# Two adapter layers on one core: x taken by halves of its features, and the LoRA A matrices turned once for all slots and dealt by GpSimd

## The chip, the cores and the metric

One core of one Trainium2 chip runs the whole kernel. The metric is device time in microseconds (us); the kernel before has a median of 157.22 us over 3 runs (156.8 to 157.28). The engines are TensorE (PE, with its weight loads as PEld), VectorE (DVE), ScalarE (ACT), GpSimd (POOL) and SyncE (SP), which issues most of the DMAs.

## The reference

x is 64 sequences of 32 tokens of 512 features, in float32. Each sequence b has one adapter id (0 to 15) and one LoRA slot (0 to 23, out of 32).

```python
x = x + einsum('bsi,boi->bso', x, weight[ids])                  # 16 matrices of 512x512
A, Bm = lora_As[slots], lora_Bs[slots]                          # 512x16 and 16x512 of each slot
x = x + einsum('bti,oi->bto', x, W) + b \
      + 2.0 * einsum('btr,bro->bto', einsum('bti,bir->btr', x, A), Bm)
```

So there is a first layer with a matrix of its own for each adapter, and a second with one shared matrix W, a bias, and a low-rank term of rank 16 for each sequence. Both have a residual. The first layer is computed in float32, the second as sums of float32r products of a high and a low part.

## The kernel before, in words

**The plan.** DVE and PE work out from the ids, in some 20 small instructions, how many sequences each adapter has, and rank the 64 sequences so that those of one adapter are neighbours and the commonest adapter comes first. The result is `table` (row of each rank, LoRA slot of each rank, adapter of each visit, and so on), which engines read into registers (`load_values`, `value_load`). `s_plan` counts the steps; `table_ready` says that all is there.

**x.** SP loads x in nine pieces (L216) into slots 3 to 6 of the ring `w_raw`, which has NW = 7 slots of 1 MB for matrices. PE turns the 16 tiles of 128 tokens (`turn_x`, L439, four 128x128 transposes each) into PSUM, in five banks in turn; ACT (L343) and, for tiles 9, 11, 13 and 15, DVE (L655) copy them to `x_all`, features on the partitions. Only when all 16 tiles are there (`raw_ready`) do ACT (L347) and DVE (L659) copy the 32 columns of each rank to its place in `xx` (`own_rank`), in groups of four ranks by turns. Matmuls on a constant tile (`keep_warm`, L432) stand between the turns.

**The first layer** goes in 16 windows, one for each visit of an adapter. Window v takes CAPS[v] sequences (8, 7, 6, 6, 5, 5, 5, then 4 each) of 32 columns; for each of four blocks of outputs (ob) PE runs four matmuls over the features (c), each as two instructions (L495). The residual is in the matrix: GpSimd adds the identity to each matrix when it has landed (`add_identity`, L292), and PE waits for it (`w_diag`). The result goes from PSUM back to `xx`, output blocks 0 and 1 by ACT (L352), 2 and 3 by DVE (L664); the next window's blocks wait for these (`x1_by_act`, `x1_by_dve`), since windows write over columns of their neighbours.

**The second layer** runs two windows behind (LAG = 2), by pairs g of tiles of 128 tokens. ACT (L360) and DVE (L668) split the columns of a pair into high and low parts (`own`). On even v PE runs `lora_h(g)` (L516) and `base` of one tile (12 matmuls, L505 to L507); on odd v `adapted` (L524, L525), `base`, `adapted`. Between `lora_h` and `adapted` lies a chain on DVE and ACT: `own_h`, `split_h`. W itself is split once by ACT (L339) and DVE (L650).

**LoRA A.** For each pair SP fetches the A rows of its eight sequences with eight DMAs of 32 KB (`lora_a_in`, L243); in the last block of each odd window PE turns them (`turn_a`, L479, four transposes), and ACT (L366) and DVE (L673) split them into `a_parts`. LoRA B rows are fetched by GpSimd's indirect DMAs (L301), and outputs are stored by the same means (L307), the last two tiles by SP and ACT.

**Orders.** Every engine's order is written out by hand and kept by semaphores; an engine works its own list strictly in that order. SP's list after x: adapter 0 in two halves of its output columns (L230, L231), adapter 1, W (`w1`), adapter 2, A rows of pair 0, adapters 3 and 4, bias, and so on; a slot is loaded again when its window is through. GpSimd's list begins with the identities of adapters 0 and 1; only then come the first two fetches of B.

## Time and profile before

| | |
|---|---|
| median of 3 runs | 157.22 us |
| the profiled execution, its own time | 156.54 us |
| its span in the profile | 154.4 us |
| PE busy | 147.6 us (96%), 964 matmul instructions |
| DVE, POOL, ACT busy | 83.1, 56.8, 54.8 us |
| DMA | 33.26 MB, 214 GB/s over the span |
| chain that ended last | PE 87%, DVE 6%, DMA 2% |

The span is what the profiler saw of the engines; the execution's own time has 2.14 us around it. Shares of busy time are means over stages that differ: PE's share is high in nearly all of them, the DMA engines are full for the first 58 us only.

### The profile page before, as it was taken

How to read it: one execution, taken by the hardware profiler on the slowest of the kernel's cores; microseconds unless marked ns; L12 is line 12 of the kernel's file. 1: busy time of each engine (PE TensorE's matmuls, PEld its weight loads, DVE VectorE, ACT ScalarE, POOL GpSimd, SP SyncE). 2: the span in 40 equal slices, each digit the busy share in tenths (PEclk: the TensorE clock that was granted, in tenths of full speed). 3: DMA queues.
4: the chain of work that ended last, by engine and by line, in shares of the span. 5: the costliest groups of instructions: out<-in, count | busy, mean ns of one | idle time of the engine just before them, and what ended most of it. 6: DMA issues, size and time to landing. Idle time of an engine off the chain costs nothing.

```text
span 154.4 us, 3036 instructions
## 1 busy us (share of the span) xinstructions
PE 147.6 (96%) x964; PEld 134.1 (87%) x964; DVE 83.1 (54%) x163; ACT 54.8 (35%) x127; POOL 56.8 (37%) x53
## 2 busy tenths in 40 slices
PE   6999799999999999999999999999999999999990
PEld 5599589999898989899989998999898989898770
DVE  0753702784834467443854585468447644736831
ACT  3177611742362316503460346204400630434300
POOL 2000148436502680248304831583258126300500
PEclk9999999999999999999999999999999999999999
DMA  4999999999999997184918581332134202500322
GB/s 101 378 393 379 393 405 340 372 406 327 377 335 372 418 310 289 55 331 129 370 35 347 171 332 41 102 111 97 36 102 136 72 28 82 162 4 0 136 70 68
DMA packets 10767, 33.26 MB, mean 215 GB/s; under 512 B 2112, under 2 KB 3328, under 8 KB 8704
## 3 DMA queue, kind: packets, MB, share of 16 engines
q1 hardware_dynamic: 8016, 24.74, 45.7%
q0 software_dynamic: 2400, 7.87, 14.0%
q10 hardware_dynamic: 336, 0.46, 1.1%
q8 instruction: 8, 0.13, 0.4%
q14 instruction: 7, 0.06, 0.1%
HBM read 28.87 MB, written 4.19 MB: 214 GB/s over the span
## 4 chain that ended last, share of the span: by engine, by line
PE 87%; DVE 6%; DMA 2%; issue 2%; ACT 1%; DVEq 0%; ACTq 0%
PE PA L495 44%; PE PB L505 8%; PE PB L506 8%; PE PB L507 8%; PE PB L516 4%; PE PA L439 4%; PE PB L479 2%; DMA mt<-meta 2%; PE PB L525 2%; PE PB L524 2%; DVE o_tok L702 1%; PE PB L432 1%; PE PB L439 1%; ACT own L360 1%; PE PA L505 1%
## 5 line engine op out<-in xcount | busy, mean ns | idle before, releaser
L495 PE MATMUL PA<-xx,w_raw 128*128 x512 | 72.2, 298 | 1.1 <-DVE xx L659 1.1
L495 PEld LDWEIGHTS PA<-xx,w_raw 128*128 128x128 f32 x512 | 69.8, 191 | 3.3 <-issue 1.5
L307 POOL DMA_INDIRECT out<-o_tok,rows x14 | 17.6, 1256 | 58.7 <-DVE o_tok L702 58.4
L292 POOL TENSOR_TENSOR w_raw<-w_raw,cst 128x512 f32<-128x512 f32 (+1 forms) x18 | 22.5, 1248 | 25.3 <-DMA w_raw<-weights 25.1
L506 PE MATMUL PB<-w_lo,own 128*128 128x512 f32 x56 | 22.0, 393 | 0.0
L505 PE MATMUL PB<-w_hi,own 128*128 128x512 f32 x56 | 22.0, 393 | 0.0
L507 PE MATMUL PB<-w_hi,own 128*128 128x512 f32 x56 | 21.8, 389 | 0.0
L664 DVE COPY xx<-PA 128x256 f32 (+4 forms) x16 | 7.7, 479 | 20.7 <-PE PA L495 20.6
L352 ACT ACTIVATE xx<-PA 128x256 f32 (+4 forms) x16 | 6.9, 431 | 29.7 <-PE PA L495 29.6
L702 DVE TENSOR_TENSOR o_tok<-PB,bias_sb 128x512 f32<-128x512 f32 x14 | 9.5, 687 | 13.9 <-PE PB L525 13.9
L301 POOL DMA_INDIRECT b_raw<-lora_b,lora_rows x16 | 15.6, 975 | 3.9 <-issue 3.7
L507 PEld LDWEIGHTS PB<-w_hi,own 128*128 128x128 f32 x56 | 10.5, 188 | 2.3
L505 PEld LDWEIGHTS PB<-w_hi,own 128*128 128x128 f32 x56 | 10.5, 188 | 2.1
L506 PEld LDWEIGHTS PB<-w_lo,own 128*128 128x128 f32 x56 | 10.5, 188 | 2.0
L360 ACT ACTIVATE own<-xx 128x1024 fp32r<-128x1024 f32 x8 | 8.5, 1060 | 10.4 <-DVE xx L664 9.2
L347 ACT ACTIVATE xx<-x_all 128x128 f32 x48 | 11.0, 299 | 0.8 <-DVE x_all L655 0.7
L673 DVE TENSOR_TENSOR a_parts<-PB,a_parts 128x512 fp32r<-128x512 f32 x8 | 5.5, 691 | 10.1 <-ACT a_parts L366 10.1
L677 DVE TENSOR_TENSOR b_lo<-b_raw,b_hi 128x512 fp32r<-128x512 f32 x16 | 10.4, 689 | 0.8
L668 DVE TENSOR_TENSOR own<-xx,own 128x1024 fp32r<-128x1024 f32 x8 | 9.8, 1220 | 2.1 <-ACT own L360 1.6
L380 ACT ACTIVATE h_parts<-h_own 64x256 fp32r<-64x256 f32 x8 | 3.3, 416 | 20.5 <-DVE h_own L692 20.5
L516 PE MATMUL PB<-own,a_parts 128*128 128x256 f32 x64 | 9.6, 293 | 0.0
L432 PE MATMUL PB<-warm 128*128 128x256 f32 (+1 forms) x28 | 8.2, 423 | 1.2 <-DVE warm L595 1.2
(97 smaller groups left out, 148.7 us busy)
## 6 DMA issues: line engine op xcount, KB each, us to landing
w_raw<-weights SPq DMA_DIRECT2D x15, 1024.0 KB, 10.8
w_raw<-x SPq DMA_DIRECT2D x7, 512.0 KB, 7.1
a_raw<-lora_a SPq DMA_DIRECT2D x64, 32.0 KB
w_raw<-weights SPq DMA_DIRECT2D x2, 512.0 KB, 7.3
w_raw<-w SPq DMA_DIRECT2D x1, 1024.0 KB, 11.4
w_raw<-x SPq DMA_DIRECT2D x2, 256.0 KB, 9.5
bias_sb<-bias SPq DMA_DIRECT2D x1, 256.0 KB, 13.0
b_raw<-lora_b,lora_rows POOLq DMA_INDIRECT x16, 6.2
```

What stands on the lines that cost most here:

```text
L292: pool.tensor_tensor(own, own, ident.unsqueeze(1).to_broadcast([P, blocks, P]), ALU.add).then_inc(w_diag, 1)
L301: pool.indirect_dma_start(b_raw[:, t % NB, :], None, lora_b, bass.IndirectOffsetOnAxis(ap=lora_rows[:, t:t + 1], axis=0))\
L307: pool.indirect_dma_start(out, bass.IndirectOffsetOnAxis(ap=rows[:, t:t + 1], axis=0), o_tok[:, t % NO, :], None).then_inc(o_out[t % NO], 16)
L347: act.activation(xx[:, :, at:at + T], x_all[:, :, bass.ds(row, T)], ACT.Copy).then_inc(ranks_by_act, 1)
L360: act.activation(own[:, g % 2, :, 0, :], xx[:, :, 2 * P * g:2 * P * g + 2 * P], ACT.Copy).then_inc(own_hi_ready, 1)
L495: mm = pe.matmul(banks(h)[:, ob % 2, 0:n], w_raw[:, slot, c, P * ob:P * ob + P], xx[:, c, bass.ds(at, n)], start=(c == 0), stop=(c == C - 1))
L505: pe.matmul(y_of(t), own[:, k, c, 0, ts], w1_hi[:, c, :], start=(c == 0), stop=False)
L506: pe.matmul(y_of(t), own[:, k, c, 0, ts], w1_lo[:, c, :], start=False, stop=False)
L507: pe.matmul(y_of(t), own[:, k, c, 1, ts], w1_hi[:, c, :], start=False, stop=False)
L516: mm = pe.matmul(h_by[:, j, :, :], a_parts[:, c, j, :, :], own[:, g % 2, c, :, P * j:P * j + P], start=(c == 0), stop=(c == C - 1))
L677: dve.tensor_tensor(b_lo[:, t % 2, :], b_raw[:, t % NB, :], b_hi[:, t % 2, :], ALU.subtract)\
L702: dve.tensor_tensor(o_tok[:, t % NO, :], y_of(t), bias_sb[:, :], ALU.add).then_inc(o_ready, 1)
```

## The change

x is loaded by halves of its features. A unit is now 256 tokens by 256 features (two tiles, half the features), again 16 units of four transposes: units 0 to 7 are features 0 to 255, units 8 to 15 the rest. SP issues five pieces of x, waits for the adapters' part of the table alone, issues the first half of adapter 0's matrix (by input features, no longer by outputs), then the other four pieces of x, then the second half. When units 0 to 7 are copied, ACT and DVE place the first half of the features of ranks 0 to 7, and PE runs features c = 0, 1 of window 0 (`first_window`), with the turning of units 10 to 15 between its blocks; c = 2, 3 follow when the rest is there. Unit 15 is copied by ACT and DVE together.

The identity is no longer added to the adapters' matrices (only to W): DVE adds the residual as it takes the result from PSUM, and takes all four output blocks (`take_x1`, now two `tensor_tensor` of PSUM and SBUF for each window, instead of one copy on ACT and one on DVE).

The A matrices of all 32 slots come in one DMA of 1 MB into a slot of the ring, between W and adapter 2. PE turns them in window 1 (16 transposes), ACT and DVE split them once into `a_slots`, and GpSimd copies eight of them for each pair into `a_parts`, which has two buffers (`deal_a`, eight `tensor_copy` of 128x128 elements with an offset from a register). The 64 small DMAs and `turn_a` in the seven later odd windows go. In the step of window 2 `base(0)` comes before `lora_h(0)`. The ring has five slots instead of seven. The constants are loaded in three DMAs, the identity first. GpSimd's first two fetches of B now wait for nothing but their row numbers.

```diff
-PLAN_DIAG, PLAN_PLACE, PLAN_ALL = 11, 16, 19
-
-NW, NB, NO = 7, 4, 3
-STAGE = 3
-W1_ITEM = 2
+PLAN_DIAG, PLAN_PLACE, PLAN_ALL, PLAN_ADAPTERS = 11, 16, 19, 20
+
+NW, NB, NO = 5, 4, 3
+STAGE = 1
+W1_ITEM, A_ITEM = 2, 3
+A_GROUPS = SLOTS * R // P
+FHALF = D // 2
+UNITS = TILES
 PIECES = ((0, 2), (2, 2), (4, 2), (6, 2), (8, 2), (10, 2), (12, 2), (14, 1), (15, 1))
+PIECES_AHEAD_OF_W = 5
 TURN_BANKS = 5
+RAW_BY_ACT = tuple(range(UNITS // 2)) + (8, 10, 12, 14, 15)
 RAW_BY_DVE = (9, 11, 13, 15)
+FIRST = CAPS[0]
 RANKS_AT_ONCE = 4
...
-        def turn_bank(i):
-            k = i % TURN_BANKS
+        def turn_bank(u, c=0):
+            if u in RAW_BY_ACT and u in RAW_BY_DVE:
+                return PB[:, 0 if c == 0 else 3, :]
+            f = u // (UNITS // 2)
+            k = u % TURN_BANKS if f == 0 else u % C + C
             return PA[:, k, :] if k < C else PB[:, k - C, :]
...
+        def x_from(k):
+            (u, n), (f, i) = PIECES[k], half_and_tile(PIECES[k][0])
+            return x[P * i:P * i + 2 * P * n, FHALF * f:FHALF * f + FHALF].rearrange("(t p) d -> p t d", p=P)
 
...
+        def first_half_of(r, row):
+            return xx[:, 0:2, (r + GAP) * T:(r + GAP) * T + T], x_all[:, 0:2, bass.ds(row, T)]
+
+        def rest_of(r, row):
+            c0 = 2 if r < FIRST else 0
+            return xx[:, c0:C, (r + GAP) * T:(r + GAP) * T + T], x_all[:, c0:C, bass.ds(row, T)]
+
+        def a_group(k):
+            by_slot = PB[:, C - 1 - k, :].rearrange("p (c s r) -> p s c r", c=C, r=R)
+            return by_slot, a_slots[:, P // R * k:P // R * k + P // R, :, 0, :], a_slots[:, P // R * k:P // R * k + P // R, :, 1, :]
...
-                    sp.dma_start(w_raw[:, 0, :, 0:2 * P], weights[bass.ds(a, 1), :, :, 0:2 * P]).then_inc(w_in[0], 16)
-                    sp.dma_start(w_raw[:, 0, :, 2 * P:D], weights[bass.ds(a, 1), :, :, 2 * P:D]).then_inc(w_first, 16)
+                    sp.dma_start(w_raw[:, 0, 0:2, :], weights[bass.ds(a, 1), :, 0:2, :]).then_inc(w_first, 16)
+                    for k in range(PIECES_AHEAD_OF_W, len(PIECES)):
+                        sp.dma_start(x_piece(k), x_from(k)).then_inc(x_in[k], 16)
+                    sp.dma_start(w_raw[:, 0, 2:C, :], weights[bass.ds(a, 1), :, 2:C, :]).then_inc(w_in[0], 16)
...
-            sp.wait_ge(table_ready, 1)
+            sp.wait_ge(s_plan, PLAN_ADAPTERS)
             for v in range(W1_ITEM):
                 adapter_in(v)
+            sp.wait_ge(table_ready, 1)
             free_slot(W1_ITEM)
             sp.dma_start(w_raw[:, W1_ITEM % NW, :, :], w1).then_inc(w_in[W1_ITEM % NW], 16)
+            free_slot(A_ITEM)
+            sp.dma_start(w_raw[:, A_ITEM % NW, :, :], lora_a.rearrange("(g p) d -> p g d", p=P)).then_inc(w_in[A_ITEM % NW], 16)
             adapter_in(2)
-            lora_a_in(0)
-            adapter_in(3)
-            adapter_in(4)
...
+            for v in range(3, NA):
                 adapter_in(v)
-                if v in (7, 10, 12, 14):
-                    lora_a_in({7: 2, 10: 3, 12: 4, 14: 5}[v])
-            lora_a_in(PAIRS - 2)
-            lora_a_in(PAIRS - 1)
...
+            def deal_a(g):
+                if g >= 2:
+                    pool.wait_ge(h_done, g - 1)
+                at = load_values(pool, f"lora{g}_", T_LORA + 2 * G * g, 2 * G, 0, (SLOTS - 1) * R)
+                for k in range(2 * G):
+                    of = a_slots[:, bass.ds(at[k] // R, 1), :, :, :]
+                    pool.tensor_copy(a_parts[:, g % 2, :, k // G, :, R * (k % G):R * (k % G) + R], of.rearrange("p s c h r -> p (s c) h r"))\
+                        .then_inc(a_dealt, 1)
...
-            pool.wait_ge(w_in[0], 16)
-            add_identity(0, 0, 2)
-            pool.wait_ge(w_first, 16)
-            add_identity(0, 2, 2)
-            add_identity_to(1)
             pool.wait_ge(lora_rows_ready, 1)
             pool.wait_ge(rows_ready, 1)
             lora_b_in(0)
             lora_b_in(1)
-            add_identity_to(2)
+            add_identity_to_w1()
+            pool.wait_ge(table_ready, 1)
+            pool.wait_ge(a_hi_ready, A_GROUPS)
+            pool.wait_ge(a_lo_ready, A_GROUPS)
+            deal_a(0)
             for v in range(NA):
-                if v + 3 <= item(NA - 1):
-                    add_identity_to(v + 3)
                 if v > LAG and v % 2 == 1:
                     store(v - LAG - 1)
                     store(v - LAG)
                 if v >= LAG and v % 2 == 0:
                     lora_b_in(v - LAG + 2)
                     lora_b_in(v - LAG + 3)
+                    if v <= NA - 2:
+                        deal_a((v - LAG) // 2 + 1)
...
+            for u in RAW_BY_ACT[:UNITS // 2]:
+                raw_x(u)
+            act.dma_start(cst[:, MASK:IDENT], consts[:, MASK:IDENT]).then_inc(s_mask, 16)
+            act.wait_ge(table_ready, 1)
+            know_rows(0)
+            raw_ready(act, UNITS // 2)
+            for r in range(FIRST):
+                if r not in RANK_BY_DVE:
+                    first_rank(r, row[r])
+            for u in RAW_BY_ACT[UNITS // 2:]:
+                raw_x(u)
+                if u == 10:
                     know_rows(2 * RANKS_AT_ONCE)
-            raw_ready(act, TILES)
+            raw_ready(act, UNITS)
...
+            def turn_x(u):
+                f, i = half_and_tile(u)
+                pe.wait_ge(x_in[piece_of(u)], 16)
+                if f == 0 and u >= TURN_BANKS:
+                    raw_ready(pe, u - TURN_BANKS + 1)
+                if f == 1:
+                    raw_ready(pe, max(UNITS // 2, u - C + (2 if u in RAW_BY_ACT and u in RAW_BY_DVE else 1)))
+                for c in range(2):
+                    for t in range(2):
+                        mm = pe.transpose(turn_bank(u, c)[:, P * (2 * c + t):P * (2 * c + t) + P],
+                                          tile_in(i + t)[:, FHALF * f + P * c:FHALF * f + P * c + P], ident)
...
+            for u in range(3, UNITS // 2):
+                turn_x(u)
+            keep_warm(1)
+            pe.wait_ge(table_ready, 1)
+            pe.wait_ge(lora_rows_ready, 1)
+            pe.wait_ge(redo_ready, 1)
+            pe.wait_ge(pads_ready, 1)
+            at = load_values(pe, "from0_", T_FROM, 4, GAP * T, (GAP + B - 1) * T)
+            turn_x(8)
+            turn_x(9)
+            keep_warm(3, to=PA[:, 3, :])
+
+            def turn_a(k):
+                pe.wait_ge(w_in[A_ITEM % NW], 16)
                 for c in range(C):
-                    mm = pe.transpose(S[:, P * c:P * c + P], a_raw[:, g % 2, P * c:P * c + P], ident)
+                    mm = pe.transpose(PB[:, C - 1 - k, P * c:P * c + P], w_raw[:, A_ITEM % NW, k, P * c:P * c + P], ident)
                 mm.then_inc(a_turned, 1)
 
+            def block(v, at, ob, cs):
+                h, slot, n = ob // 2, item(v) % NW, widest(v) * T
+                for c in cs:
+                    mm = pe.matmul(banks(h)[:, ob % 2, 0:n], w_raw[:, slot, c, P * ob:P * ob + P],
+                                   xx[:, c, bass.ds(at, n)], start=(c == 0), stop=(c == C - 1))
+                if ob % 2 == 1 and C - 1 in cs:
+                    mm.then_inc(mm_half, 1)
+
+            def first_window(at):
+                pe.wait_ge(first_by_act, FIRST - up_to(FIRST, RANK_BY_DVE))
+                pe.wait_ge(first_by_dve, up_to(FIRST, RANK_BY_DVE))
+                pe.wait_ge(w_first, 16)
+                block(0, at, 0, (0, 1))
+                block(0, at, 1, (0, 1))
+                turn_x(10)
+                turn_x(11)
+                block(0, at, 2, (0, 1))
+                for u in range(12, UNITS):
+                    turn_x(u)
+                block(0, at, 3, (0, 1))
+                pe.wait_ge(ranks_by_act, FIRST - up_to(FIRST, RANK_BY_DVE))
+                pe.wait_ge(ranks_by_dve, up_to(FIRST, RANK_BY_DVE))
+                pe.wait_ge(w_in[0], 16)
+                for ob in range(C):
+                    block(0, at, ob, (2, 3))
+
             def window(v, at):
-                slot, n, need = item(v) % NW, widest(v) * T, ranks_for(v)
+                need = ranks_for(v)
                 pe.wait_ge(ranks_by_act, need - up_to(need, RANK_BY_DVE))
                 pe.wait_ge(ranks_by_dve, up_to(need, RANK_BY_DVE))
+                pe.wait_ge(w_in[item(v) % NW], 16 * (item(v) // NW) + 16)
                 for ob in range(C):
-                    h = ob // 2
-                    if ob == 3 and v >= LAG - 1 and v % 2 == 1:
-                        turn_a((v - LAG + 1) // 2)
+                    if v == LAG - 1 and ob >= 2:
+                        turn_a(2 * ob - 4)
+                        turn_a(2 * ob - 3)
                     if ob % 2 == 0:
...
+                        pe.wait_ge(x1_ready, 2 * v + ob // 2 - 1)
+                    block(v, at, ob, range(C))
...
             def base(t):
+                if t == 0:
+                    pe.wait_ge(a_lo_ready, A_GROUPS)
+                    pe.wait_ge(own_lo_ready, 1)
...
-                pe.wait_ge(a_lo_ready, g + 1)
+                pe.wait_ge(a_dealt, 2 * G * (g + 1))
...
+                    if v == LAG:
+                        base(0)
                     lora_h((v - LAG) // 2)
-                    base(v - LAG)
+                    if v > LAG:
+                        base(v - LAG)
...
+            def take_x1(v, h, to, at):
+                n, obs = widest(v) * T, slice(2 * h, 2 * h + 2)
+                dve.wait_ge(mm_half, 2 * v + h + 1)
+                dve.tensor_tensor(xx[:, obs, bass.ds(to, n)], banks(h)[:, :, 0:n], xx[:, obs, bass.ds(at, n)], ALU.add)\
+                    .then_inc(x1_ready, 1)
...
                     split_own((v - LAG) // 2)
+                take_x1(v, 0, to[v % 4], at[v % 4])
                 if v == LAG - 1:
                     split_w1(0)
                     split_w1(1)
-                if v >= LAG - 1 and v % 2 == 1:
-                    split_a((v - LAG + 1) // 2)
-                take_x1(v, to[v % 4])
+                take_x1(v, 1, to[v % 4], at[v % 4])
+                if v == LAG - 1:
+                    for k in range(A_GROUPS):
+                        split_a(k)
...
```

## Rows read from the trace of the kernel before

**Rows 1.** The page's slices of the span, 3.86 us each

```profile
PE   6999799999999999999999999999999999999990
...
PEclk9999999999999999999999999999999999999999
...
GB/s 101 378 393 379 393 405 340 372 406 327 377 335 372 418 310 289 55 331 129 370 35 347 171 332 41 102 111 97 36 102 136 72 28 82 162 4 0 136 70 68
```

**Rows 2.** Stages: PE, PEld, DVE, ACT, POOL busy (x instructions), clock, DMA share, GB/s

```profile
6.40:16.43 10.03, 10.03 (x117) 9.37 (x117) 5.09 (x22) 6.65 (x12) 0.00 (x0) 1.00 1.05 384
16.43:18.62 2.19, 1.09 (x6) 0.63 (x6) 1.94 (x8) 1.48 (x8) 0.72 (x1) 1.00 1.10 387
18.62:25.76 7.14, 7.13 (x33) 6.32 (x34) 0.48 (x4) 1.87 (x8) 3.70 (x4) 1.00 1.03 398
25.76:32.33 6.57, 6.57 (x39) 6.52 (x38) 4.97 (x7) 3.74 (x7) 2.92 (x3) 1.00 1.01 362
32.33:37.49 5.16, 5.16 (x34) 5.16 (x33) 3.24 (x8) 1.75 (x3) 3.03 (x3) 1.00 1.05 374
37.49:41.19 3.70, 3.70 (x22) 3.21 (x22) 3.17 (x5) 0.38 (x1) 2.93 (x3) 1.00 1.00 337
```

**Rows 3.** Chain that ended last: start, us, what

```profile
0.73 3.08 DMA mt<-meta
...
9.71 0.22 PE PB L432 x2
...
11.04 0.87 PE PA L439 x8
...
37.49 0.95 PE PB L516 x8
```

**Rows 4.** Timeline of the first 20 us: start, us, engine, line, work

```profile
9.12 0.22 DVE L638 CAST table<-PB 1x80 int32<-1x80 f32 x1
...
9.48 0.15 DVE L642 TENSOR_SCALAR table<-PB 1x16 int32<-1x16 f32 x1
...
10.70 0.63 SPq L230 DMA_DIRECT2D w_raw<-weights  x1
...
10.90 2.30 ACT L343 ACTIVATE x_all<-PA 128x512 f32<-128x512 f32 x4
...
17.34 1.71 ACT L347 ACTIVATE xx<-x_all 128x128 f32 x8 [0.71 <-DVE x_all L655]
```

**Rows 5.** Groups by form: line, engine, shapes, busy, mean ns, idle before

```profile
L668 DVE TENSOR_TENSOR own<-xx,own 128x1024 fp32r<-128x1024 f32 x8 | 9.8, 1220 | 2.1 <-ACT own L360 1.6 <-issue 0.5
...
L479 PE MATMUL PB<-cst,a_raw 128*128 128x128 f32 x32 | 4.8, 273 | 0.0
```

**Rows 6.** GpSimd's identities of 128x256 and 128x512, and its set-up

```profile
19.77 0.72 POOL L292 TENSOR_TENSOR w_raw<-w_raw,cst 128x256 f32<-128x256 f32 x1 [1.84 <-DMA w_raw<-weights]
...
22.31 1.27 POOL L292 TENSOR_TENSOR w_raw<-w_raw,cst 128x512 f32<-128x512 f32 x1 [1.81 <-DMA w_raw<-weights]
...
L292 POOLq MODIFY_POOL_CONFIG  x2: 7/8/8, 1.6 to 1.7; - x2
```

**Rows 7.** Timeline of POOL and DVE around one pair, 98 to 111 us

```profile
98.68 1.71 POOL L307 DMA_INDIRECT out<-o_tok,rows  x1 [1.81 <-DVE o_tok L702]
...
104.13 1.29 POOL L292 TENSOR_TENSOR w_raw<-w_raw,cst 128x512 f32<-128x512 f32 x1
110.63 1.01 POOL L307 DMA_INDIRECT out<-o_tok,rows  x1 [5.21 <-DVE o_tok L702]
...
103.63 2.07 DVE L692 TENSOR_TENSOR h_own<-h_all,cst 64x256 f32<-64x256 f32 x1
```

**Rows 8.** Timeline of the end: DVE around the last window, PE at adapted(14)

```profile
138.64 0.69 DVE L673 TENSOR_TENSOR a_parts<-PB,a_parts 128x512 fp32r<-128x512 f32 x1 [2.42 <-ACT a_parts L366]
...
139.25 0.42 DVE L664 COPY xx<-PA 128x256 f32 x1
...
146.50 0.50 PE L524 MATMUL PA<-b_hi,h_parts 128*128 128x512 f32 x1 [0.26 <-DVE h_parts L696]
```

More of the change, by code:

```diff
@@ L62, in up_to, with piece_of, half_and_tile @@
     return sum(k < n for k in chosen)
-def piece_of(i):
-    return max(k for k, (first, n) in enumerate(PIECES) if first <= i)
+def piece_of(u):
+    return max(k for k, (first, n) in enumerate(PIECES) if first <= u)
+def half_and_tile(u):
+    return u // (UNITS // 2), 2 * (u % (UNITS // 2))
 def two_adapter_layers(nc, x, meta, weights, w1, bias, lora_a, lora_b, consts, out):
@@ L135, in two_adapter_layers @@
         x_in = [sem(f"x_in{k}") for k in range(len(PIECES))]
-        a_in = [sem(f"a_in{k}") for k in range(2)]
         b_in = [sem(f"b_in{k}") for k in range(NB)]
@@ L468, in _ @@
             mm.then_inc(lora_ps_ready, 1)
-            for i in range(3, TILES):
-                turn_x(i)
-                if i % 2 == 1:
-                    keep_warm(1, P)
-            def turn_a(g):
-                pe.wait_ge(a_in[g % 2], 128 * (g // 2) + 128)
-                if g >= 1:
-                    pe.wait_ge(a_lo_ready, g)
+            for u in range(3, UNITS // 2):
[3 more added lines that the diff above has]
+            pe.wait_ge(lora_rows_ready, 1)
@@ L490, in window @@
                     if ob % 2 == 0:
-                        pe.wait_ge(w_diag, item(v) + 2 if v > 0 else h + 1)
-                        if v >= 1:
-                            pe.wait_ge((x1_by_act, x1_by_dve)[h], v)
-                    for c in range(C):
-                        mm = pe.matmul(banks(h)[:, ob % 2, 0:n], w_raw[:, slot, c, P * ob:P * ob + P],
-                                       xx[:, c, bass.ds(at, n)], start=(c == 0), stop=(c == C - 1))
-                    if ob % 2 == 1:
-                        mm.then_inc(mm_half, 1)
+                        pe.wait_ge(x1_ready, 2 * v + ob // 2 - 1)
@@ L525, in adapted @@
                 pe.matmul(y_of(t), h, b_lo[:, t % 2, :], start=False, stop=True).then_inc(tile_done, 1)
[L527 to L531 removed]
+            first_window(at[0])
+            for v in range(1, NA):
                 if v % 4 == 0:
@@ L636, in _ @@
             dve.wait_ge(tables_ps_ready, 1)
+            step(dve.tensor_copy(table[:, T_ADAPTER_OF:T_TO], table_ps[:, T_ADAPTER_OF:T_TO]))
+            assert steps[0] == PLAN_ADAPTERS
             step(dve.tensor_scalar(table[:, T_LORA:T_LORA + B], table_ps[:, T_LORA:T_LORA + B], float(R), None, ALU.mult))
-            step(dve.tensor_copy(table[:, T_ADAPTER_OF:T_TO], table_ps[:, T_ADAPTER_OF:T_TO]))
             step(dve.tensor_copy(table[:, T_ROW:T_ROW + B], table_ps[:, T_ROW:T_ROW + B]))
@@ L719, in know_rows @@
                                load_values(dve, f"row{r}_", T_ROW + r, RANKS_AT_ONCE, 0, (B - 1) * T)))
-            for r in RANK_BY_DVE[::RANKS_AT_ONCE]:
-                know_rows(r)
-            for i in RAW_BY_DVE:
-                raw_x(i)
-            raw_ready(dve, TILES)
+            know_rows(RANKS_AT_ONCE)
+            raw_ready(dve, UNITS // 2)
+            for r in RANK_BY_DVE:
+                if r < FIRST:
+                    first_rank(r, row[r])
+            for u in RAW_BY_DVE:
+                raw_x(u)
+                if u == 11:
+                    know_rows(3 * RANKS_AT_ONCE)
+            raw_ready(dve, UNITS)
             asked = 0
@@ L729, in _ @@
                     if asked in RANK_BY_DVE:
+                        if asked not in row:
+                            know_rows(asked)
                         own_rank(asked, row[asked])
@@ L740, in _ @@
                     split_w1(1)
-                if v >= LAG - 1 and v % 2 == 1:
-                    split_a((v - LAG + 1) // 2)
-                take_x1(v, to[v % 4])
+                take_x1(v, 1, to[v % 4], at[v % 4])
+                if v == LAG - 1:
+                    for k in range(A_GROUPS):
+                        split_a(k)
                 if v == LAG:
+                    dve.wait_ge(s_mask, 16)
                     dve.wait_ge(s_bias, 16)
```

157 lines of the change are left out of this document (64 added, 93 removed).

## The prediction

> **What bounds the kernel now.** I read the slices of the span first: PE stands at 9 tenths in all but the first, fifth and last slices, and its granted clock is full, 2.4 GHz, throughout [rows 1]. So the kernel is bound by PE's work from about 6.4 us to 150 us, and only three things can move the end: PE work that goes or comes, gaps in PE's list, and the dead time before window 0 and behind the last tile. The windows view gives the early stages [rows 2]. PE turns x without a gap from 6.40 to 16.43 (10.03 busy of 10.03). Then come 2.19 us in which it holds only warming matmuls, while the last tile is copied and the ranks of window 0 are placed. Window 0 takes 7.14 us (18.62 to 25.76), window 1 with one turning of A 6.57, window 2 5.16, `lora_h(0)` with `base(0)` 3.70, all packed. The transfers run at 362 to 398 GB/s in these stages, so the early DMA stream is full too, but PE does not wait for it. From there on PE is packed to the tail.
>
> **Part 1, the front: nothing gained, I take +0.15.** The hope is window 0 started on half of x. I follow the engines.
>
> The table is earlier for SP. The adapters' copy now leads the table copies, and PE does the table's matmuls ahead of one unit's turning; I put its end at 9.0 instead of 9.34 (9.12 + 0.22). SP issued its first matrix 1.07 us behind the end of the whole table (9.48 + 0.15 to 10.70) [rows 4], so now at about 10.1. An unqueued load of 92 KB took 3.08 us [rows 3]; 524 KB are 1.1 us more at 385 GB/s: the first half matrix lands at 14.3 at the latest. Five pieces of x are through by about 10.5, so the DMA engines idle for some 1.5 us, and the rest of x lands later than now.
>
> PE must turn eight units and ACT alone copies them. ACT takes 0.575 us for each (2.30 for four) [rows 4]. Unit 2 is turned by 9.35, unit 3 by 10.05, so ACT ends unit 7 at 10.05 + 5 x 0.575 = 12.9. Units 8 and 9 wait for that: 0.87 for the two [rows 3] gives 13.9; three warming matmuls of 256 columns, each twice the 0.22 of 128 [rows 3], stand ahead of the window: 15.2. The first ranks (four each on ACT and DVE, 0.21 each [rows 4]) are placed by 14.3, so neither they nor the matrix are last; the warming is.
>
> From 15.2: three half blocks of 0.89 (7.14 / 8), six units of 0.44, which is 5.3 us, and all units are turned at 20.5 if x is there. It is: from 11.7 the stream must bring 0.52 MB of matrix, 1.57 of x and, new in this place, 0.52 of B: 2.6 MB at 0.385 is 18.5. The fourth half block ends at 21.4. Behind the last unit come its copy and eight ranks; before that took 2.19 [rows 2], now the copy is shared (0.42 for 256 columns [rows 8] for 0.69), so 1.9: the second half starts at 22.4 and ends 3.57 later, near 25.9. Before it was 25.76. So what the early start gives, the later x, the ACT copies and the gap of 1 us take. Bounds: -2.0 (copies and x keep pace and warming is all the wait) to +1.5 (x with its runs of 1 KB instead of 2 is slower).
>
> **Part 2, window 1: +0.3 and +1.3.** Window 1 waits for `take_x1(0,0)` on DVE. DVE has queued ahead of it seven rank copies and three loads of table values to registers; a load is between nothing and SP's 1.07. At 0.66 each DVE comes to it at 25.5 and ends at 26.2: +0.3, between 0 and 1.3. Then PE turns all of A here: 16 transposes where four stood, 12 x 0.109 = 1.3. A must have landed by 29: 11.7 + (2.6 + 0.52 + three matrices of 1.05) / 0.377 = 28.4. It just does; 0 to 1 us of wait. Window 1 ends at 25.9 + 0.3 + 6.57 + 1.3 = 34.1, window 2 5.16 later at 39.25.
>
> **Part 3, own and A ready: +0.35.** Between the end of window 1 and `base(0)` DVE has its second half of the residual (0.6), four A splits (0.69 each [rows 8]), four ranks (0.8) and `split_own(0)` (1.22 [rows 5]): 34.1 + 5.4 = 39.5, with latency 39.6. `base(0)` waits for the last: +0.35; 0 to 1.5. ACT's part is done earlier.
>
> **Part 4, dealing: 0.** GpSimd starts at the last A split, 37.5, loads the slots (at most 1.07) and copies eight times. The trace has no such copy. A two-input operation took 0.72 for 256 elements and 1.27 for 512 [rows 6], 0.55 for 256 more: 0.45 at 128. Eight are 3.6: 42.2. PE wants them behind `base(0)`, 39.6 + 2.75 = 42.35. No wait, with nothing to spare. The ends are 0.12 a copy (slope alone, halved) and 1.27 (the 512 row): 0 to +6.4 us. By the Trainium skill, GPSIMD Engine Reference, section 4.1, operations with one input run on GpSimd at about VectorE's rate; that would put a copy near the low end and the wait at 0 as well; no copy is in the trace to show it. For later pairs there is room: from the second store's end (100.39) to the next store (110.63) are 10.2 us [rows 7], fetches of B and copies have them to themselves, since the identities (1.28 each, 22.5 in all) are gone.
>
> After `lora_h(0)` PE is at 39.6 + 3.70 = 43.3 against 41.19 [rows 2]: +2.1.
>
> **Part 5, what comes back.** In the seven later odd windows `turn_a` is gone: 32 matmul records of L479 were eight turnings [rows 5] at 0.44: 7 x 0.436 = -3.05, all on PE's packed list. DVE loses seven A splits (0.69) and gets sixteen more residual takes of 0.42: +2 us in a span of 110 with idle time, no wait for PE, since a window's second half is taken while `lora_h` and `base` run. ACT loses the takes. The lower DMA load helps nobody: the queue is idle half the time there.
>
> **Part 6, the tail: -0.25.** DVE's A split at 138.64 kept `take_x1` to 139.25, and behind it `split_own` and the two outputs; PE then waited 0.26 for `h_parts` [rows 8]. Without the split the chain starts 0.5 us earlier and the gap closes. The last `base`, `adapted` and stores are as they were.
>
> **Sum.** 0.15 + 0.3 + 1.3 + 0.35 + 0 - 3.05 - 0.25 = -1.2 us on the profiled execution: 156.54 becomes 155.3 (span 153.2). The median of the runs lies 0.68 above the profiled execution; with that, 156.0.
>
> **Rivals.**
> - *The front does gain.* If copies and x keep pace, the second half of window 0 starts near 20.8 and every later step moves by 1.5 us. For it: PE's packed work up to there is 1.5 us less than my times. Against: the one-engine copies. 156.0 - 1.5 = 154.5.
> - *The stream is late.* The idle DMA stretch near 11 us, B ahead of matrices, and A (1 MB) ahead of adapter 2 push A past ob 2 of window 1, and the gap there is 1 to 1.5 us. For it: 28.4 against 29. Against: rates of 362 to 398 hold with PE at work. 156.0 + 1.1 = 157.1, no change.
> - *Dealing is the new wait.* `lora_h(0)` stands behind eight copies. At 0.9 us each they end at 37.5 + 1.07 + 7.2 = 45.8, PE waits 3.4: 159.4. It decides from 0.67 us a copy on, where the wait of 1.7 us makes the whole slower by 0.5. Against: the slope of rows 6.
> - *GpSimd's first copy is slow.* The set-up instruction ran at 1.6 us, and the first identity after a pause of 15 us was no slower than the second (0.72 [rows 6]), so the trace speaks against a cost at a first use; but the copy is another operation. If 6 us stood ahead of it, `lora_h(0)` would wait 5.9: 161.9. The Trainium skill, GPSIMD Engine Reference, section 2.1, says that the first call of a freshly loaded GpSimd kernel waits about 6 us for its code, unseen in the profile; by that rule this rival is the forecast, by the row it is not.
>
> **How the numbers follow.** Forecast 0.47 (155.2 to 156.7), front gains 0.22, stream late 0.14, dealing 0.12, first copy 0.05. The bound for a change that can be measured is 0.3%, 0.47 us: faster is below 156.75. Faster 0.69, same 0.14, slower 0.17. The range is 153.9 to 158.1: it takes the front's gain with half a us more and the milder waits, and leaves most of the two dealing cases out.
>
> **What would show it.** Right: L495's first matmul near 15, the second half of window 0 at 22 to 22.5 behind the ranks, window 0 ending within 0.5 of 25.8; 16 transposes of A between 29 and 33; `lora_h(0)` ending near 43.3; odd steps later shorter by 0.44; no PE wait at `adapted(14)`. Wrong: PE waiting for POOL ahead of `lora_h(0)`; copies over 0.67; PE waiting for a DMA at the 16 transposes or in the second half; a granted clock of half, 1.2 GHz, in the front, where PE now has gaps; or regular waits on `xx` from DVE between windows, which would mean that the takes are late in every step, the part of this argument that I have priced at nothing.

## The result, and the profile after

| | before | after |
|---|---|---|
| median of 20 runs each | 158.28 us (156.8 to 161.47) | 156.93 us (155.98 to 158.64) |
| ratio of the runs, 95% interval | | 0.9928 (0.9899 to 0.9957) |
| the profiled execution, and its span | 156.54, 154.4 us | 157.06, 155.1 us |

The ratio is not the quotient of the two medians, because it leaves out every run that is over 1.5% above the fastest of its kernel. By it the changed kernel is 0.7% faster; beside 29 runs of the kernel before on another occasion (E7 below) it was 0.9955 (0.9929 to 0.9980). The forecast was 0.78% in the ratio and 156.0 us in time; the time came out 0.9 us above that. And the two profiled executions stand the other way round: the span grew by 0.7 us, where the prediction had -1.2. Both have to be explained.

The chain of the changed kernel, up to the end of its first `lora_h` (start, us, what):

```profile
10.63 8.72 DMA w_raw<-x
...
19.40 1.11 PE PB L467 x8
...
20.52 10.55 DMA w_raw<-lora_a
...
31.12 1.09 PE PB L513 x8
32.21 1.51 PE PA L519 x8
33.72 0.88 PE PB L513 x8
34.60 6.71 PE PA L519 x40
...
44.13 0.95 PE PB L574 x8
```

Of the first 31 us, 19 are two DMAs: the piece of x with units 12 and 13, and the load of A. Before, no DMA but that of `meta`, at 0.73, stood in this chain [rows 3]. The stages (columns as in [rows 2]):

```profile
6.26:14.67 8.41, 7.62 (x87) 6.45 (x86) 4.25 (x24) 5.41 (x13) 2.07 (x2) 1.00 1.05 314
14.67:21.30 6.63, 5.75 (x38) 4.83 (x37) 1.38 (x2) 1.53 (x3) 0.00 (x0) 1.00 1.06 377
21.30:23.62 2.32, 1.09 (x8) 0.64 (x5) 1.48 (x9) 2.08 (x11) 0.00 (x0) 1.00 1.01 415
23.62:31.12 7.50, 6.74 (x33) 5.98 (x33) 2.76 (x10) 2.17 (x8) 1.31 (x1) 1.00 1.01 401
```

Against [rows 2]: the stream ran at 314 GB/s until the first half of window 0 began, where it had 384 while x was turned, and PE, which had turned x without a gap, now has gaps in all four. In the list of waits (waiting, for whom, us in total, times, longest) these are the ones on PE's path:

```profile
PEld PB L467 <- DMA w_raw<-x: 2.4, 3, 1.3
...
PE PA L519 <- DVE xx L723: 1.2, 1, 1.2
...
PE PB L513 <- DMA w_raw<-lora_a: 0.8, 1, 0.8
```

PE's timeline at the places of the prediction's steps (start, us, engine, line, work, idle before):

```profile
14.88 1.89 PE L519 MATMUL PA<-xx,w_raw 128*128 x8
16.61 1.04 PE L467 MATMUL PB<-cst,w_raw 128*128 128x128 f32 x8
17.48 1.03 PE L519 MATMUL PA<-xx,w_raw 128*128 x4
19.40 2.13 PE L467 MATMUL PB<-cst,w_raw 128*128 128x128 f32 x16 [0.88 <-DMA w_raw<-x]
21.36 1.03 PE L519 MATMUL PA<-xx,w_raw 128*128 x4
...
147.15 0.50 PE L582 MATMUL PA<-b_hi,h_parts 128*128 128x512 f32 x1 [0.26 <-DVE h_parts L762]
```

and GpSimd's first dealing:

```profile
40.65 2.16 POOL L325 CAST a_parts<-a_slots 128x128 fp32r x8 [10.89 <-issue]
```

### The profile page after: what moved, and what is told of

Same layout as the page of the kernel before. It is cut to its first block, busy times and chain, and to the rows that moved or that the text cites. A ratio compares the mean times of both kernels' runs of the same rounds, so it can differ in the third digit from the quotient of the medians.

```text
span 155.1 us, 2887 instructions
## 1 busy us (share of the span) xinstructions
PE 146.0 (94%) x938; PEld 131.2 (85%) x938; DVE 78.0 (50%) x179; ACT 45.6 (29%) x112; POOL 57.1 (37%) x100
## 3 DMA queue, kind: packets, MB, share of 16 engines
q1 hardware_dynamic: 7776, 23.69, 42.8%
HBM read 27.82 MB, written 4.19 MB: 206 GB/s over the span
## 4 chain that ended last, share of the span: by engine, by line
PE 80%; DMA 12%; DVE 3%; SPq 1%; issue 1%; ACT 0%
PE PA L519 38%; PE PB L563 8%; PE PB L564 8%; PE PB L565 8%; DMA w_raw<-lora_a 7%; DMA w_raw<-x 6%; PE PB L574 4%; PE PB L456 3%; PE PB L583 2%; PE PB L582 2%; PE PB L513 1%; DVE o_tok L768 1%; PE PB L467 1%; PE PA L467 1%; PE PA L564 1%; PE PA L563 1%
## 5 line engine op out<-in xcount | busy, mean ns | idle before, releaser
L519 PEld LDWEIGHTS PA<-xx,w_raw 128*128 128x128 f32 x512 | 69.1, 191 | 3.3 <-issue 1.6
L330 POOL DMA_INDIRECT out<-o_tok,rows x14 | 16.1, 1152 | 48.4 <-DVE o_tok L768 48.1
L728 DVE TENSOR_TENSOR xx<-PA,xx 128x256 f32 (+4 forms) x32 | 15.4, 482 | 27.7 <-PE PA L519 27.5
L325 POOL CAST a_parts<-a_slots 128x128 fp32r x64 | 21.8, 386 | 10.9 <-issue 10.9
L315 POOL DMA_INDIRECT b_raw<-lora_b,lora_rows x16 | 16.7, 1044 | 14.1 <-DVE lora_rows L780 9.7
L396 ACT ACTIVATE h_low<-PB 64x256 f32<-64x256 f32 x8 | 3.1, 382 | 46.7 <-PE PB L574 46.7
L565 PEld LDWEIGHTS PB<-w_hi,own 128*128 128x128 f32 x56 | 10.5, 188 | 2.3
L563 PEld LDWEIGHTS PB<-w_hi,own 128*128 128x128 f32 x56 | 10.5, 188 | 2.1
L564 PEld LDWEIGHTS PB<-w_lo,own 128*128 128x128 f32 x56 | 10.5, 188 | 2.0
L374 ACT ACTIVATE xx<-x_all 128x128 f32 (+1 forms) x48 | 10.4, 289 | 0.2 <-DVE x_all L715 0.2
L392 ACT ACTIVATE b_hi<-b_raw 128x512 fp32r<-128x512 f32 x16 | 9.2, 614 | 0.0
L574 PEld LDWEIGHTS PB<-own,a_parts 128*128 128x128 f32 x64 | 8.3, 191 | 0.2
```

Of the source, the lines that this page charges most:

```text
L315: pool.indirect_dma_start(b_raw[:, t % NB, :], None, lora_b, bass.IndirectOffsetOnAxis(ap=lora_rows[:, t:t + 1], axis=0))\
L325: pool.tensor_copy(a_parts[:, g % 2, :, k // G, :, R * (k % G):R * (k % G) + R], of.rearrange("p s c h r -> p (s c) h r"))\
L330: pool.indirect_dma_start(out, bass.IndirectOffsetOnAxis(ap=rows[:, t:t + 1], axis=0), o_tok[:, t % NO, :], None).then_inc(o_out[t % NO], 16)
L374: act.activation(to, of, ACT.Copy).then_inc(ranks_by_act, 1)
L519: mm = pe.matmul(banks(h)[:, ob % 2, 0:n], w_raw[:, slot, c, P * ob:P * ob + P], xx[:, c, bass.ds(at, n)], start=(c == 0), stop=(c == C - 1))
L563: pe.matmul(y_of(t), own[:, k, c, 0, ts], w1_hi[:, c, :], start=(c == 0), stop=False)
```

## The experiments

Ratios are to the kernel before, run beside each kernel on the same chip, with 95% intervals. E1 to E4, E5 to E8 and E9 to E11 ran on three chips, whose own medians of the kernel before were 156.94, 157.53 and 157.54 us. So runs inside one of the three groups can be compared in us, and runs of different groups only by their ratios.

**E1, the kernel before once more.** No edit.

> The kernel before, unchanged, run and profiled a second time. Its 20 executions lie between 156.8 and 161.5 us, the profiled one at 156.54, while those of the changed kernel lie between 156.0 and 157.4. Theory (the gain over many executions is the loss of waits that the first profile does not show): this second trace has PE waits of 1 to 3 us in all, on matrices, on the identities of GpSimd or on xx, that the first one lacks, and its span is 155.5 to 157. Rival (the spread lies outside the span, or is spread evenly over all instructions): the span is again near 154.4 and PE packed from window 0 on, while the executions differ. Ratio 1.000.

Measured 157.44 us, 1.0022 (0.9976 to 1.0068), span 155.1. Neither theory as I put it: the span grew by 0.7, but PE is packed again from window 0 on. All of it lies ahead of that. PE's timeline:

```profile
6.73 1.09 PE L439 MATMUL PA<-cst,w_raw 128*128 128x128 f32 x8 [0.27 <-DMA w_raw<-x]
...
19.24 5.01 PE L495 MATMUL PA<-xx,w_raw 128*128 x22 [1.12 <-ACT xx L347]
```

The first piece of x landed later, turning began at 6.73 instead of 6.40, and PE waited for x twice more on the way; window 0 began at 19.24 instead of 18.62 [rows 2]. From there to the end it is 135.86 us here and 135.78 in the first profile. The last piece of x landed at 16.17 here and at 15.56 in the first profile, so all of the stream is 0.6 us later. The 154.4 on which the prediction rests is near the quick end: the executions of the kernel before on these three chips span 154.1 to 157.9 us. So the pair of profiles understates the change. What makes other executions 3 us longer is not shown by these two traces.

**E2, the kernel before with x in runs of 1 KB.**

```diff
-                sp.dma_start(x_piece(k), x[P * i:P * i + P * n, :].rearrange("(t p) d -> p t d", p=P)).then_inc(x_in[k], 16)
+                for f in range(2):
+                    sp.dma_start(x_piece(k)[f], x[P * i:P * i + P * n, D // 2 * f:D // 2 * f + D // 2].rearrange("(t p) d -> p t d", p=P)).then_inc(x_in[k], 16)
...
```

> The kernel before, with x in 18 DMAs whose runs are 1 KB instead of 9 with runs of 2 KB; same order, same bytes. Theory (part of the late stream is the shorter run): the rate from 4 to 12 us falls from about 390 to about 355 GB/s, as in the changed kernel, x and all behind it land 1 us later, but PE, which turns x without a gap until 16.43, still hides most of it: 0 to +0.7 us. Rival (the rate in the changed kernel is low for another reason, the small DMAs of constants or the idle stretch): the rate stays at 380 to 395 and the time is the same within 0.2%.

Measured 159.67 us, 1.0148 (1.0095 to 1.0201): the rate came as expected, the time did not. Stretches of 2 us of E2, with the columns of [rows 2]:

```profile
4.00:6.00 2.00, 1.36 (x5) 0.78 (x3) 1.78 (x12) 0.00 (x0) 0.00 (x0) 1.00 0.96 258
6.00:8.00 2.00, 0.95 (x7) 0.74 (x8) 1.09 (x7) 0.00 (x0) 0.00 (x0) 1.00 0.82 201
8.00:10.00 2.00, 2.00 (x21) 1.45 (x20) 0.43 (x2) 1.19 (x2) 0.00 (x0) 0.55 1.03 344
10.00:12.00 2.00, 2.00 (x32) 1.63 (x31) 0.84 (x6) 0.60 (x1) 0.00 (x0) 0.50 1.09 363
12.00:14.00 2.00, 2.00 (x12) 2.00 (x11) 0.69 (x6) 1.00 (x2) 0.00 (x0) 0.50 1.10 349
```

The full stream runs at 344 to 363 GB/s where [rows 2] has 384. But the 18 DMAs also start the stream badly (258, 201), the first piece is turned at 7.45, PE stands half idle at 6 to 8 us, and then turns x at half the granted clock, 1.2 GHz, until past 14. From 7.45 on PE is packed and has turned x at 20.1, although the last of x had landed at 17.8: so it is the late start and the half clock, and not the landings behind them, that cost the 3 us. The edit doubled the number of DMAs as well, so its time says nothing of 1 KB runs alone; its full stretches do.

**E3, B later.** In the changed kernel GpSimd gets `pool.wait_ge(w_in[0], 16)` ahead of `lora_b_in(0)`.

> The changed kernel, with GpSimd's first two fetches of B (0.52 MB) waiting until the second half of adapter 0's matrix has landed. Theory (B ahead of the rest of x makes units 12 to 15 late): these units land about 1 us earlier, PE's wait for x at 19.4 falls from 0.9-1.3 us to under 0.3, the second half of window 0 starts about 1 us earlier, but A then lands as late as before (the bytes are only moved), so of this 0.2 to 0.8 us stays: ratio to the kernel before 0.988 to 0.992. Rival (the idle stretch of the DMA engines and the 1 KB runs are what makes x late): x moves by under 0.4 us, no change to the changed kernel, 0.993.

Measured 157.01 us, 1.0025 (0.9977 to 1.0073), span 154.8. The second half of window 0 started at 23.14 instead of 23.62, and A was wanted and waited for as before:

```profile
19.40 11.40 DMA w_raw<-lora_a
...
30.84 1.09 PE PB L514 x8
```

B ahead of x is worth 0.3 to 0.5 us there (against E7 and the profile after). The waits of PE for x and for A stay: the last piece of x landed at 20.5 instead of 20.8, and A's wait is 1.0 us here. No gain can be told from none. The changed kernel itself did not run on this chip, and here E3 is no faster than the kernel before.

**E4, all of x ahead of the first matrix.** `PIECES_AHEAD_OF_W = 9` instead of 5.

> The changed kernel, with all nine pieces of x issued at the start, ahead of adapter 0's matrix, so that the DMA engines have no idle stretch near 12 us. Theory (the idle stretch costs the early stream 1 us or more, and everything behind it): all of x is turned by 18, the first half of window 0 starts later (its matrix lands near 16.5 instead of 14.4), the second half starts near 22.5 instead of 23.6, A lands by 30 instead of 31.1: 1 us less, ratio about 0.987. Rival (the early first half is worth more than the idle stretch costs): the first half's delay of 2 us passes through to the second half, and the time is the same or up to 1 us more, ratio 0.993 to 1.0.

Measured 162.12 us, 1.0318 (1.0270 to 1.0366): 5 us lost, and neither the theory nor the rival had it. The chain and three stretches of E4:

```profile
11.35 8.44 DMA w_raw<-weights
...
20.03 2.89 PE PA L519 x8
```

```profile
18.00:20.00 2.00, 0.00 (x0) 0.00 (x0) 0.00 (x0) 0.00 (x0) 0.00 (x0) 1.00 1.07 415
20.00:22.00 2.00, 1.97 (x7) 1.68 (x8) 0.00 (x0) 0.00 (x0) 0.00 (x0) 0.74 1.02 422
22.00:24.00 2.00, 2.00 (x10) 1.71 (x9) 0.00 (x0) 0.19 (x1) 0.00 (x0) 0.50 0.11 33
```

SP was busy issuing x until 10.3 us, so it issued the matrix at 11.35 instead of 9.75; then it took 8.4 us from issue to landing (4.6 in the changed kernel), behind x and beside what was issued after it. All of x had landed at 17.1. PE waited 4.5 us for it, then worked at half clock; and since units 10 to 15 are turned behind that wait, their ring slots came free late and the stream ran dry at 33 GB/s. An early half window binds PE's list, and through it the ring, to one DMA. The second half of window 0 began at 29.12, 5.5 us later than in the changed kernel.

**E5, the residual alone.** The kernel before with `take_x1` and the identity of the changed kernel; x, A, ring and orders as before.

```diff
+                dve.tensor_tensor(xx[:, obs, bass.ds(to, n)], banks(h)[:, :, 0:n], xx[:, obs, bass.ds(at, n)], ALU.add)\
+                    .then_inc(x1_ready, 1)
```

> The kernel before with one part of the change alone: the residual is added by DVE as it takes the result (two takes for each window), and no identity is added to the adapters' matrices; x, the A rows and all orders are as before. Theory (this part costs and gains nothing on PE's list: PE waits for neither side): ratio 0.997 to 1.003. Rival (the sixteen more operations on DVE, or the earlier free GpSimd, move the end): PE waits on xx between windows, 0.5 to 2 us more.

Measured 156.90 us, 0.9962 (0.9930 to 0.9994). Just outside the theory's range, whose low edge (0.997) lies in the interval; PE waits for no `xx` between windows, its window 0 began at 19.27, and from there to the end it is 135.8 us, as in both traces of the kernel before. So the trace shows no place for the 0.4%.

**E6, the part on x undone.** E5 with A turned once and dealt, `base(0)` ahead of `lora_h(0)`, and a ring of five slots:

```diff
-NW, NB, NO = 7, 4, 3
-STAGE = 3
+NW, NB, NO = 5, 4, 3
+STAGE = 1
...
+            free_slot(A_ITEM)
+            sp.dma_start(w_raw[:, A_ITEM % NW, :, :], lora_a.rearrange("(g p) d -> p g d", p=P)).then_inc(w_in[A_ITEM % NW], 16)
```

> The changed kernel with the part on x undone: x in full rows of 2 KB ahead of all matrices, one load of constants, window 0 whole, matrices of adapter 0 in two halves of outputs, B behind adapter 1; residual by DVE and A turned once and dealt are kept. Theory (the x part costs 2 us by its late stream, which eats what the A part gives): window 0 starts at 18.6 to 19.3, ends by 26.4, A lands by 27.5 and PE does not wait for it, window 1 ends near 34, and the seven later odd windows give 3.05 back: span 153.0 to 153.7, ratio 0.985 to 0.991, 1 to 2 us less than the changed kernel. Rival (A's share of the stream, 1 MB ahead of adapter 2, makes the wait in any front): PE waits for A or adapter 2 here too, and the time is that of the changed kernel within 0.5 us.

Measured 155.09 us, 0.9867 (0.9825 to 0.9910), span 153.1: as the theory had it. The chain of E6:

```profile
19.26 10.20 PE PA L483 x48
29.45 0.87 PE PB L463 x8
30.33 1.52 PE PA L483 x8
31.84 0.87 PE PB L463 x8
32.72 6.72 PE PA L483 x40
...
42.24 0.95 PE PB L507 x8
```

A is there when PE comes to it at 29.45. Against E5, A turned once is worth 1.8 us (156.90 to 155.09). Against E7, the part on x costs 1.8 us (155.09 to 156.93). That is a bundle: beside x by halves and the early half window it holds the order of B (behind adapter 1 in E6), the adapters' table first, the constants in three loads and the last unit copied by two engines. Of these E9 and E11 below try two; the constants and the table were not tried alone.

**E7, the changed kernel once more.** No edit.

> The changed kernel, unchanged, beside the others on the same chip and with a second trace. Theory (its front is set by the stream of DMAs, so it varies little, while the front of the kernel before varies with the landing of the first piece of x): span 154.5 to 155.3, ratio 0.990 to 1.002 by the chip's runs of the kernel before. Rival: another place of wait than x at 19 us and A at 30 us in this trace.

Measured 156.93 us, 0.9955 (0.9929 to 0.9980), span 155.2, with the same waits: the second half at 23.41, A turned at 31.19. The first piece of x landed 0.6 us later than in the profile after (6.44 instead of 5.88), and yet the second half began 0.2 us earlier. In these two traces the front does not follow the first landing, as the one of the kernel before did in E1.

**E8, A ahead of W** in SP's list; the two pairs of lines change places.

> The changed kernel with A ahead of W in SP's list. Theory (PE's wait of 0.8 to 1.1 us for A in window 1 is a plain matter of order in the full stream): A lands near 28, the wait is gone, W's parts come 2.7 us later (ready near 36, wanted at 40), window 2 ends 0.8 to 1 us earlier, ratio 0.005 to 0.007 below the changed kernel's on the same chip. Rival (the next wait is as late: the split of A behind the end of window 1, or W's low part, now late): the wait moves to base(0) and under 0.3 us is left.

Measured 156.80 us, 0.9961 (0.9937 to 0.9984): the rival. A's wait is gone (its turning starts at 29.84), window 1 ends 1.3 us earlier, and nearly all of that stands again ahead of `base(0)`. DVE in E8:

```profile
33.51 1.23 DVE L710 TENSOR_TENSOR w_lo<-w_raw,w_hi 128x1024 fp32r<-128x1024 f32 x1 [2.71 <-ACT w_hi L362]
35.06 1.22 DVE L710 TENSOR_TENSOR w_lo<-w_raw,w_hi 128x1024 fp32r<-128x1024 f32 x1 [0.32 <-ACT w_hi L362]
36.20 0.62 DVE L728 TENSOR_TENSOR xx<-PA,xx 128x448 f32 x1
36.73 2.47 DVE L739 TENSOR_TENSOR a_slots<-PB,a_slots 128x512 fp32r<-128x512 f32 x4
```

W's split now comes late on DVE, and `take_x1(1,1)`, the A split and `split_own(0)` queue behind it; PE waits 1.0 us for `own`.

**E9, E6 with B early.** E6 without its `pool.wait_ge(w_in[1], 16)`.

> The kernel with x undone (full rows of x, residual by DVE, A dealt), with GpSimd's first two fetches of B as early as in the changed kernel, behind nothing but their row numbers. Theory (B ahead of matrices is a small part of the late stream, for 0.52 MB are only moved): the last tiles of x are turned 0.5 to 1 us later, window 0 starts that much later, A still lands before it is wanted: +0.4 to +1.0 us on the kernel with x undone, ratio 0.991 to 0.996. Rival (B is a large part of why the changed kernel is late): +1.5 us or more. Other rival: fetches at 11 us find room in the stream, 0.

Measured 155.71 us, 0.9901 (0.9866 to 0.9937); its trace is the shorter one (span 152.6, window 0 at 18.63). The last tiles of x were not late. The intervals of E6 and E9 overlap, so no cost and no gain is shown. With B in the same place, the rest of the part on x costs the difference from 0.9901 to E7's 0.9955, some 0.9 us; the two intervals overlap at their edge.

**E10, six pieces of x ahead.** `PIECES_AHEAD_OF_W = 6` in the changed kernel.

> The changed kernel with six pieces of x ahead of adapter 0's matrix instead of five: the idle stretch of the DMA engines at 11 to 13 us is filled by 0.5 MB. Theory (the idle stretch makes the stream late by about 1 us): the rate at 11 to 13 us stays near 350, the matrix lands 1 to 1.4 us later than at 14.4 and with it the first half starts near 15.8, but units 12 to 15 and A land up to 1 us earlier; 0.3 to 0.8 us less than the changed kernel, ratio about 0.991. Rival (the matrix is then as late as with all nine ahead, by the number of DMAs queued before it): the matrix lands past 17, PE waits, 1 us or more is lost.

Measured 156.01 us, 0.9886 (0.9846 to 0.9926). The changed kernel did not run on this chip; its ratios were 0.9955 and 0.9928, so E10 is 0.6 to 1.1 us below it, and the interval of the second overlaps E10's. The stretch from 11 to 13 us, of the changed kernel and of E10:

```profile
11.00:13.00 2.00, 1.45 (x12) 1.07 (x11) 0.32 (x3) 1.59 (x5) 1.35 (x2) 1.00 0.88 213
```

```profile
11.00:13.00 2.00, 1.60 (x13) 1.23 (x12) 0.32 (x3) 1.55 (x4) 1.41 (x2) 1.00 1.09 369
```

The matrix lands 0.7 us later (15.02), the last piece of x lands no earlier (21.3) and the second half starts no earlier (23.86), but A lands 0.9 us earlier (30.2) and is no longer waited for: its turning starts at 30.44 instead of 31.12.

**E11, the last tile of x copied by two engines.** In E6 tile 15 is turned into two banks and ACT and DVE take half the features each.

```diff
+            if i == TILES - 1 and c >= 2:
+                return PB[:, 3, :]
...
+                to, of = place_raw(act, i) if i < TILES - 1 else place_raw(act, i, 0, 2)
```

> The kernel with x undone, and the last tile of x copied by ACT and DVE together, half the features each, from two banks. Theory (window 0 waits for the last tile's copy, 0.69 us, and the ranks): the copy takes 0.4, window 0 starts 0.2 to 0.3 us earlier behind the last turning, ratio 0.985 (0.9867 without). Rival (the register loads of PE or DVE ahead of the ranks are last): nothing, within 0.1 us.

Measured 154.52 us, 0.9813 (0.9774 to 0.9852), span 152.1: the lowest of the study, 1.9% under the kernel before. By the ratios it is some 2.2 us under the changed kernel (E7). Its interval overlaps that of E6, so the runs do not show the gain of the shared copy; the trace does, for PE's wait ahead of window 0 falls from 0.86 us (E6 and E9) to 0.60:

```profile
18.23 6.09 PE L486 MATMUL PA<-xx,w_raw 128*128 x27 [0.60 <-ACT xx L345]
```

## Why the prediction was right and wrong

**The ratio came out near, by luck.** The forecast was 156.0 against 157.22, a ratio of 0.992; measured were 0.9928 and 0.9955. The time, 156.93, is 0.9 us above the forecast and beyond 156.75, the prediction's own bound for a change that can be seen. The ratio is near because the kernel before was slower as well: 158.28 in 20 runs, where the prediction had 157.22 from three. And the 0.9 us is itself a difference of two errors. The profiled execution was to take 155.3 and took 157.06, 1.8 us more; but it lies 0.13 above the median of its kernel, where the prediction had put it 0.68 below.

The spans show the terms. The sum was -1.2 us and the pair of spans has +0.7:

| term, us | forecast | measured |
|---|---|---|
| the front, to the end of window 0 | +0.15 | +1.4 (23.62 + 3.57 against 25.76) |
| window 1 waits for `take_x1(0,0)` | +0.3 | 0 |
| PE waits for A | 0 | +0.8 |
| all of A turned in window 1 | +1.3 | +1.5 |
| `own` and the A splits ahead of `base(0)` | +0.35 | 0 |
| dealing | 0 | 0 |
| no place found, up to `lora_h(0)` | | +0.2 |
| behind `lora_h(0)`, tail and all | -3.3 | -3.2 |

So the error is in the front, and in the wait for A that follows from the same stream. That the kernel before was near its quick end in its profile (E1) does not explain this error, which lies in the changed kernel's own trace; it only makes the pair look worse than the runs.

**The step that failed is part 1: "all units are turned at 20.5 if x is there. It is."** The stream was to bring all of x by 18.5. The last piece landed at 20.8 and unit 15 was turned at 21.3, after waits for x. The second half of window 0 began at 23.62 instead of 22.4, and window 1's third block would have begun 1.5 us behind [rows 2], where I had 0.45 with part 2's term. The count was "from 11.7 the stream must bring" 2.6 MB, at 385 GB/s. This is what it did from 11.7 to the landing of the last piece, columns as in [rows 2]:

```profile
11.70:20.82 9.12, 7.68 (x48) 6.31 (x47) 2.22 (x7) 3.21 (x9) 1.72 (x2) 1.00 1.04 343
```

That is 3.1 MB at 343 GB/s. By the sizes of the packets in the trace, 2.5 MB are those of the sum (1.57 of x, 0.52 of B, 0.42 left of the first half matrix); the rest is 0.46 MB of the second half matrix and adapter 1, issued behind x, and 0.13 of constants. At 343 instead of 385 the 2.6 MB take 0.8 us longer, and the 0.5 MB more take 1.5 us: together the 2.3 us by which x was late. What stands behind the two:
- Bytes beside x. What was issued behind the last pieces of x moved beside them. The four pieces behind the first half matrix landed at 15.7, 19.4, 20.1 and 20.8, with B, constants and the second half matrix between and beside them; in E3, without B, they landed at 15.6, 17.8, 18.5 and 20.5, so the last one still came 2.0 us behind the one before it. Where the first matrix was issued 1.7 us (E4) or 4.7 us (the kernel before) behind the last piece of x, that piece landed 0.9 and 0.7 us behind the one before it. No run held back the second half matrix and adapter 1 alone, so this share, the larger, is counted and not tested.
- Runs of 1 KB. In E4, which has no slack stretch, 8 to 12 us ran at 348 GB/s; the kernel before has 391 in the same stretch, E6 390, and E2's full stretches 344 to 363. For all 4.19 MB of x that is 4.19 / 0.348 - 4.19 / 0.391 = 1.3 us: 0.8 in the first five pieces, which landed by 11.85 ("through by about 10.5"), and 0.5 in the last four. The prediction had this as a bound, "with its runs of 1 KB instead of 2 is slower", and put nothing of it into the sum. The Trainium skill, DMA: Bandwidth & Descriptors, section Specifications, gives 512 B as the smallest transfer for full rate; here 1 KB runs lose 11%.
- The slack stretch: 213 GB/s at 11 to 13 us, when nearly all that moved was the first half matrix; (348 - 213) x 2 = 0.27 MB or 0.8 us. The sum had left out the time up to 11.7. E10 fills the stretch, and A lands 0.9 us earlier; but x and the second half come no earlier, so it is what stands behind x that pays for it.
- B ahead of the rest of x: 0.3 to 0.5 us by E3; with full rows (E9) no cost is shown. It was in my sum.

**Part 2** had A landing at 28.4 against a need at 29, with 0 to 1 us of wait as a bound and "the stream is late" as a rival. That rival is what happened: A landed at 31.1 and PE waited 0.8 to 1.0 us for it. The rival gave 157.1 and "no change" for this case; the median was 156.93. The turning cost 1.5 us (16 transposes in 1.09 + 0.88 against 0.44), not 1.3. The +0.3 for register loads on DVE didn't occur: `take_x1(0,0)` ran at 25.79, with window 1 only due at 27.2.

**Part 3**, +0.35: nothing. PE itself came 1.5 us later to `base(0)`, so `own` was ready. E8 shows that the wait is next in line: with A early, and W's split late for it, it takes nearly all that A gives.

**Part 4**, dealing: right, no wait. Eight copies took 2.16 us, 0.27 each where I took 0.45; they ended at 42.8, `lora_h(0)` started at 44.1. Both rivals on GpSimd fall: the copies would have had to cost 0.67, and only 1.3 us lie between the last A split (39.32) and the first copy (40.65), a time in which GpSimd loads eight registers. But the room was small: at 0.45 each, from 40.65, the copies would have ended at 44.25, 0.1 us behind PE. By the Trainium skill, GPSIMD Engine Reference, section 2.1, a freshly loaded kernel's first call waits about 6 us; this first copy shows none of it. The Trainium skill, GPSIMD Engine Reference, section 4.1, has one-input operations at about VectorE's rate; the trace agrees roughly, for GpSimd's 64 copies took 0.30 us each in the median and VectorE's copies of the same 128x128 elements (L723) 0.22.

**Part 5**, -3.05: right. From the end of the first `lora_h` and `base(0)` (45.08, before 41.19 [rows 2]) the lag of 3.9 us shrank to 0.7 at the end, by 3.2. E6 against E5 shows the A part whole: -1.8 us, where the prediction's terms for it (+1.3, +0.35, -3.05, -0.25) make -1.65.

**Part 6**, -0.25: wrong. The gap before `adapted(14)` is still 0.26 us. `take_x1` is no longer kept back, but in DVE's list two outputs stand between it and `own_h`, and these wait for PE's `tile_done`; by that order the head start is lost. No run tested it.

**The clock** stayed at full in both profiles of the changed kernel (means 1.000 and 0.995) in spite of their gaps; it fell to 0.5 in E2 and E4, after stretches with PE half or wholly idle.

So A turned once carries the change (1.8 us), the residual on DVE gives a measured 0.4% that no trace places, and the part named first, with all that was bundled into it, costs 1.8 us: an earlier window 0 was bought with slower rows, a slack stretch, x mixed with other loads and a list of PE's that waits for single DMAs. The start of window 0 was worth little, because what PE does first must still be followed by the rest of x.

## What to carry to other kernels

Where a stream of DMAs is full and PE just isn't waiting for it, price a new order by bytes at the rate of its own run length, add the bytes that are issued behind it and will move beside it, and allow for every stretch in which too little is queued; a gain of PE time ahead of the stream comes back as a wait behind it. Work that is done for all slots once (A here) is worth its bytes if it takes instructions from the packed engine. Take two profiles of the kernel before when the expected effect is under 1%: here the two differ by 0.7 us, all of it ahead of window 0, where every piece of x landed later.

## What the hardware showed that I had not expected

- Loads of x with runs of 1 KB ran at 348 GB/s (E4, 8 to 12 us), with 2 KB at 390 (E6) and 391 (before).
- A 512 KB load took 8.4 us from issue to landing with nine pieces of x issued ahead of it (E4), 5.3 with six (E10), 4.6 with five (the profile after).
- The last 256 KB piece of x landed 2.0 us behind the one before it when a matrix was issued 0.8 us behind it (E3), and 0.9 us when that came 1.7 us behind it (E4).
- GpSimd copied 128x128 elements of float32r, with offsets from registers, at one in 0.27 us (eight in 2.16).
- PE was busy 1.36 and 0.95 us of two stretches of 2 us near the start of E2, and the granted clock was then 0.55, 0.50 and 0.50 in the next three; in E4 PE did nothing for 4.5 us, and the clock was 0.74 and 0.50 in the two stretches that followed.
